# Layer 3's attention: the last products of two tensors move from GpSimd to VectorE, with new task orders

### What does this kernel compute?

```python
ln_out = _ln(hidden_states, ln_w, ln_b)
q  = _ln(_fp8_linear_pertensor(ln_out, wq, wq_scale, q_in_scale).reshape(b, s, g, hpg, d), qln_w, qln_b)
k  = _ln(_fp8_linear_pertensor(ln_out, wk, wk_scale, k_in_scale).reshape(b, s, g, d), kln_w, kln_b)
v  = _fp8_linear_pertensor(ln_out, wv, wv_scale, v_in_scale).reshape(b, s, g, d)
core = _gqa(q, k, v).reshape(b, s, nh * d)
qx = _ln(_fp8_linear_pertensor(ln_out, wqx, wqx_scale, qx_in_scale).reshape(b, s, g, hpg, d), qxln_w, qxln_b)
kx, vx = jnp.split(jnp.einsum('bsi,oi->bso', cond, w_kv_x), 2, axis=-1)
kx = _ln(kx.reshape(b, sc, g, d), kxln_w, kxln_b)
xout = _gqa(qx, kx, vx.reshape(b, sc, g, d)).reshape(b, s, nh * d)
catq = _div_clamp_fp8(jnp.concatenate([core, xout], axis=-1), proj_smooth)
return jnp.einsum('bsi,oi->bso', catq, wproj) * (proj_in_scale * proj_w_scale)
```

### What was edited?

In both passes the task `quantise` runs on VectorE and no longer on GpSimd. In the own pass it is an add over 128x1024 values, a subtraction over 128x256 and one over 128x768; in the cross pass one subtraction over 128x256. The semaphore between the two halves of the rounding falls away in the own pass. There VectorE centers one unit of heads where it centered two, and GpSimd five where it centered four. Both lists of tasks are replaced by others with the same tasks.

```diff
-    OWN_HERE, CROSS_HERE = (1, 4), (2,)
+    OWN_HERE, CROSS_HERE = (2,), (2,)
...
     OWN_ORDER = [
...
-        ("p", "project", 1), ("c", "center here", 1), ("p", "keep", 1), ("a", "turn", 0), ("c", "center", 2),
...
-        ("r", "quantise", 0), ("a", "turn", 1), ("p", "statistics", 2), ("a", "turned", 1), ("c", "turn", 0),
...
+        ("a", "turn", 0), ("c", "center here", 2), ("p", "keep", 1), ("p", "project", 1), ("c", "center", 1),
...
+        ("a", "exponential", 3), ("a", "maximum", 3), ("a", "apply", 1), ("a", "scale", 1), ("r", "quantise", 0),
...
     CROSS_ORDER = [
...
-        ("a", "round", 2), ("r", "quantise", 0), ("c", "affine", 2), ("a", "output", 1), ("a", "scale", 3),
...
+        ("r", "quantise", 0), ("a", "turned", 0), ("p", "project", 0), ("a", "exponential", 1),
...
-            magic_ready = sem("magic_ready")
...
-                    def quantise(b, k):
-                        if own:
-                            pool.wait_ge(magic_ready, at_batch(b, 1, 1))
-                            nc.gpsimd.tensor_tensor(value16[:, :, :, :], value16[:, :, :, :], magic[:, :, :, :], ALU.add)
-                            nc.gpsimd.drain()
...
-                    steps(pool, {("p", "inverse"): inverse, ("c", "center"): center, ("r", "quantise"): quantise})
+                    pool.wait_ge(consts_in, 16 * len(loads))
+                    steps(pool, {("p", "inverse"): inverse, ("c", "center"): center})
...
+                    def quantise(b, k):
+                        if own:
+                            v.drain()
+                            v.tensor_tensor(value16[:, :, :, :], value16[:, :, :, :], magic[:, :, :, :], ALU.add)
+                            v.drain()
+
+                            wait(dve, values_projected, at_batch(b, M, -M))
+                            v.tensor_tensor(cols(mats.xqx, b).rearrange("p (c n) -> p c n", c=2),
+                                            value16[:, 3, :, :], magic[:, 3, :, :], ALU.subtract)
+                            v.tensor_tensor(xq[:, parity(b), :, :, :], value16[:, 0:3, :, :],
+                                            magic[:, 0:3, :, :], ALU.subtract).then_inc(xq_ready, 1)
+                        else:
+                            q = parity(b)
+                            dve.wait_ge(ctx_high, at_batch(b, 1, 1))
+                            v.tensor_tensor(ctx_parts[:, q, 1, :, :], ctxs[:, q, :, :],
+                                            ctx_parts[:, q, 0, :, :].bitcast(F32), ALU.subtract).then_inc(ctx_split, 1)
```

More of the change, by code:

```diff
@@ L2607 @@
         ("a", "maximum", 1), ("r", "value", 0), ("a", "scores", 1), ("p", "statistics", 0), ("a", "exponential", 1),
-        ("p", "project", 1), ("c", "center here", 1), ("p", "keep", 1), ("a", "turn", 0), ("c", "center", 2),
-        ("p", "project", 2), ("a", "turned", 0), ("a", "normalise", 1), ("r", "turn", 1), ("a", "next weights", 0),
[3 rows of a table removed]
[L2613 to L2617, removed]
[3 rows of a table removed]
-        ("p", "statistics", 5), ("a", "next weights", 3), ("c", "affine", 3), ("p", "inverse", 0),
-        ("a", "output", 2), ("p", "deviation", 0), ("c", "affine", 4), ("c", "turn", 5), ("a", "add", 0),
-        ("c", "affine", 5), ("a", "output", 3),
+        ("a", "turn", 0), ("c", "center here", 2), ("p", "keep", 1), ("p", "project", 1), ("c", "center", 1),
+        ("r", "turn", 1), ("a", "turned", 0), ("a", "normalise", 1), ("p", "project", 2), ("a", "next weights", 0),
[3 rows of a table added]
+        ("a", "normalise", 2), ("p", "keep", 3), ("a", "scores", 3), ("a", "next weights", 1), ("a", "turn", 2),
[3 rows of a table added]
+        ("a", "round", 1), ("c", "affine", 1), ("a", "next weights", 2), ("a", "apply", 2), ("p", "statistics", 3),
[3 rows of a table added]
+        ("p", "statistics", 5), ("a", "next weights", 3), ("a", "scale", 3), ("p", "inverse", 0), ("a", "output", 2),
+        ("p", "deviation", 0), ("c", "affine", 4), ("c", "turn", 5), ("a", "add", 0), ("c", "affine", 5),
+        ("a", "output", 3),
     ]
@@ L2626 @@
         ("a", "scores", 0), ("a", "exponential", 0), ("a", "maximum", 0), ("c", "project values", 0),
-        ("c", "keep values", 0), ("a", "normalise", 0), ("c", "center", 0), ("c", "project values", 1),
-        ("r", "value", 0), ("a", "scores", 1), ("a", "maximum", 1), ("c", "keep values", 1), ("a", "turn", 0),
-        ("a", "exponential", 1), ("c", "center here", 2), ("p", "project", 0), ("p", "keep", 0),
[14 rows of a table removed]
+        ("c", "keep values", 0), ("a", "normalise", 0), ("c", "project values", 1), ("c", "center", 0),
+        ("c", "keep values", 1), ("a", "maximum", 1), ("a", "scores", 1), ("r", "value", 0), ("a", "turn", 0),
+        ("r", "quantise", 0), ("a", "turned", 0), ("p", "project", 0), ("a", "exponential", 1),
+        ("c", "center here", 2), ("a", "apply", 0), ("p", "keep", 0), ("a", "normalise", 1), ("p", "project", 1),
[13 rows of a table added]
     ]
@@ L3089, in magic_task @@
                         round_fp8_magic16(nc, *(t[:, :, :, :].rearrange("p k c n -> p (k c n)")
-                                                for t in (value16, exponent, magic))).then_inc(magic_ready, 1)
+                                                for t in (value16, exponent, magic)))
+                    def quantise(b, k):
[13 more added lines that the diff above has]
+                                            ctx_parts[:, q, 0, :, :].bitcast(F32), ALU.subtract).then_inc(ctx_split, 1)
                     def statistics(b, r):
@@ L3170, in _ @@
                              ("a", "maximum"): maximum, ("a", "normalise"): normalise,
-                             ("a", "round"): round_task, ("a", "add"): add}
+                             ("a", "round"): round_task, ("a", "add"): add, ("r", "quantise"): quantise}
                     if own:
```

### What does the profiler show before the change?

How to read it: one execution, slowest core, us unless ns; L and a number is a source line. 1 busy time by engine, 2 the same in 40 slices (tenths; PEclk the granted TensorE clock), 3 DMA queues, 4 the chain that set the end, 5 groups by cost and what they waited for, 6 DMA issues and landing times. The chain is left out here.

```text
span 2970.3 us, 46347 instructions
## 1 busy us (share of the span) xinstructions
PE 2299.3 (77%) x14574; PEld 1684.4 (57%) x14574; DVE 1884.8 (63%) x3739; ACT 1496.7 (50%) x3353; POOL 1513.7 (51%) x1487
## 2 busy tenths in 40 slices
PE   4887233685897567589558888885999996899997
PEld 2333012344655334278437767764888885788885
DVE  3777387565445445355568888875787885666565
ACT  0667252572120036334358777864777784444443
POOL 5442001630000243167257777763888893788882
PEclk9999665797998779879879999997999998899999
DMA  5232100443040223323220000001000000234343
GB/s 127 63 89 65 50 0 30 131 142 140 4 168 8 65 55 92 75 83 94 57 76 1 0 0 0 0 29 51 6 5 5 5 1 18 79 114 114 104 112 91
DMA packets 119750, 174.63 MB, mean 59 GB/s; under 512 B 25389, under 2 KB 79693, under 8 KB 116383
## 3 DMA queue, kind: packets, MB, share of 16 engines
q1 hardware_dynamic: 119583, 172.53, 20.4%
HBM read 122.49 MB, written 11.48 MB: 45 GB/s over the span
## 5 line engine op out<-in xcount | busy, mean ns | idle before, releaser
L478 DVE TENSOR_REDUCE a_mraw<-a_first_ps 128x4 f32<-128x1024 f32 (+1 forms) x256 | 310.6, 1222 | 150.2 <-PE a_first_ps L329 149.8
L386 ACT ACTIVATE a_et<-a_second_ps 128x1024 f32<-128x1024 f32 x256 | 262.4, 1025 | 163.5 <-PE a_second_ps L347 161.3
L2820 POOL TENSOR_SCALAR a3x_raw<-a3x_raw,a3x_mu,a3x_dev 128x128 f32<-128x128 f32 x320 | 286.2, 906 | 4.8 <-issue 4.8
L2820 POOL TENSOR_SCALAR a3o_raw<-a3o_raw,a3o_mu,a3o_dev 128x128 f32<-128x128 f32 x256 | 231.9, 917 | 4.8 <-issue 4.8
L1669 DVE TENSOR_TENSOR f3e_hidden_low<-f3e_hidden,f3e_hidden_high 128x512 fp32r<-128x512 f32 x96 | 119.8, 1247 | 124.8 <-ACT f3e_hidden_high L1627 124.5
L1538 POOL TENSOR_TENSOR f3e_product<-f3e_silu,f3e_up 128x512 f32<-128x512 f32 x96 | 143.3, 1495 | 71.2 <-PE f3e_u_ps L1554 44.2
L364 PE MATMUL a_o_ps<-a_et,a_vt 128*32 128x256 f32 x2048 | 169.0, 403 | 7.0 <-ACT a_osb L416 5.7
L347 PE MATMUL a_second_ps<-a_qs,a_ks 64*128 64x256 bf16 (+2 forms) x896 | 118.7, 300 | 63.0 <-ACT a_et L386 53.9
L329 PE MATMUL a_first_ps<-a_ks,a_qs 64*128 64x256 bf16 (+2 forms) x1280 | 122.8, 267 | 20.6 <-DMA a_ks<-a_parts 10.4
L347 PEld LDWEIGHTS a_second_ps<-a_qs,a_ks 64*128 64x128 bf16 (+1 forms) x896 | 42.2, 96 | 164.7 <-ACT a_et L386 128.5
L1620 ACT ACTIVATE f3e_silu<-f3e_g_ps 128x512 f32<-128x512 f32 x96 | 57.5, 599 | 145.4 <-PE f3e_g_ps L1554 140.2
(11 more groups left out here) (547 smaller groups left out, 6964.0 us busy)
## 6 DMA issues: line engine op xcount, KB each, us to landing
f_w<-in_f_w SPq DMA_DIRECT2D x16, 1216.0 KB, 8.5
a_qs<-a_parts SPq DMA_DIRECT2D x144, 128.0 KB, 2.4
f_raw<-in_f_w SPq DMA_DIRECT2D x60, 256.0 KB, 3.3
a_ks<-a_parts SPq DMA_DIRECT2D x96, 128.0 KB, 2.5
f3e_spread<-f3e_shares SPq DMA_DIRECT2D x64, 192.0 KB, 3.0
f2e_spread<-f2e_shares SPq DMA_DIRECT2D x36, 256.0 KB, 3.4
f3e_spread<-f3e_shares SPq DMA_DIRECT2D x64, 128.0 KB, 3.0
f_raw<-in_f_w SPq DMA_DIRECT2D x60, 128.0 KB, 3.3
```

Source lines behind the costliest of these rows:

```text
L386: self.nc.scalar.activation(self.et[:, g % self.WAVES_HELD, :, :], self.second_ps[:, :, :], ACT.Exp, scale=self.scale).then_inc(self.e_rea ...
L478: v.tensor_reduce(out, self.first_ps[:, g % 2, :, :].rearrange("p u (c n) -> p u c n", n=N), AX.X, ALU.max).then_inc(self.max_taken, 1)
L2820: mm = nc.gpsimd.tensor_scalar(head, head, mu[:, h:h + 1], dev[:, h:h + 1], ALU.subtract, ALU.mult)
```

### How long did it take before?

| | before |
|---|---|
| median of 3 runs, us | 2976.89 (2973.78 to 2979.11) |
| profiled execution, us | 2972.09 |
| its span, us | 2970.3 |
| TensorE busy over the span, us | 2299.3 (77%) |
| VectorE busy, us | 1884.8 (63%) |
| ScalarE busy, us | 1496.7 (50%) |
| GpSimd busy, us | 1513.7 (51%) |

### What did the forecast say?

Helpers' waits bound the own pass (about 13% to be had), a full TensorE the cross pass (zero gain). VectorE's 3.7 us less against 2.2 more, counted as 1.5 to 2 us over 16 batches, gave 2951 us, range 2925 to 2977.

### What happened to the run time?

Run time went down by 1.2%.

| | before | after |
|---|---|---|
| median, us (4 runs each) | 2975.34 | 2938.74 |
| lowest to highest, us | 2968.94 to 2979.11 | 2936.58 to 2940.66 |
| span of the profiled execution, us | 2970.3 | 2936.1 |
| start of the own pass to its last sum into X, us | 559.5 | 531.2 |
| from there to the last sum of the cross pass, us | 473.2 | 466.6 |

The ratio of after to before is 0.9878, 95% interval 0.9861 to 0.9895: 36.6 us less between the medians. The two profiled spans differ by 34.2 us, and that splits up: 28.3 us in the own pass, 6.6 us from its end to the end of the cross pass, 1.9 us before the own pass, and 2.6 us given back after the cross pass. The stretches are read from the first row normalisation (tile `a3o_xs`) and the last sums into `X`.

The account below looks back on a forecast made before the run.

Parts of the forecast that it names:

- The main cause: Own pass: VectorE's centering unit takes 3.99 us beside GpSimd's rounding product, the other 1.10; unit and product both go away.
- The price of the products on VectorE: Own pass: the rounding products moved to VectorE cost it 0.9 + 0.3 + 0.8 us and drains, about 2.2 us per batch.
- The centering that was to cost 3.7 us less per batch: Own pass: VectorE centers one unit instead of two, and the remaining one should cost about 1.1 us: 3.7 us less.
- the mean that the sum used: Own pass, VectorE before: eight centerings of 599 ns on average, 4.8 us per batch.
- The step that was right in its total and wrong in its reason: Own pass: VectorE's net saving of 1.5 us per batch counted as 1.5 to 2 us on the path, 24 to 32 us.
- The step that failed: Cross pass: TensorE busy 49.78 of 50 us, so helpers' gains cannot move the end: zero gain.
- The forecast's strongest way to the other side: Cross pass: TensorE waits for VectorE's context split, 0.7 us per batch; with no own-pass gain 2988 us; slower: chance 0.14.
- GpSimd's load: Own pass: GpSimd loses three products per batch, the widest 2.17 us, and gains four centerings; the two about cancel.

### Why was the prediction right, and where its sum was not?

**The whole.** 2951 us was forecast, 2925 to 2977, faster with chance 0.72; 2938.74 was measured, 36.6 us less than before. The side and the range held. The gain is nearly half as large again as the some 25 us that the likeliest time amounted to: the forecast gave nothing to the cross pass and took the low end of its estimate for the own pass, 24 to 32 us.

**The main cause**, in the own pass (28.3 of the 34.2 us between the two traces): GpSimd's elementwise products over two tensors stopped VectorE while they ran. Four centerings took VectorE 3.99 us beside them and 1.10 without, single ones up to 2252 ns; after the change none takes over 430. With the products alone moved to VectorE, the old order and two centering units kept, the kernel took 2957.93 us against 2970.60, and the own pass 15.4 us less. With one 1.96 us add that nothing reads put back on GpSimd in the changed kernel the time rose by 28.5 us (26.0 in the own pass of the trace), with a power of 2.33 us that does not stop VectorE by 15.7 (16.2). The shorter instruction costs more, and over another wait: with the add TensorE's waits for VectorE's roundings in the own pass rise from 0.7 to 24.2 us and those for GpSimd's centerings only from 9.8 to 11.3, while the power raises the latter to 26.4 and the former to 1.0. So a single instruction per batch that stops VectorE costs nearly all of the 26.0 us by that stop.

**The price of the products on VectorE** was forecast as about 2.2 us per batch; they take 1.94. The centering that was to cost 3.7 us less per batch costs 5.3 - 1.4 = 3.9 us less in the stretch from 1700 to 1940 us. The units of 3.99 and 1.10 us that were set side by side as one batch's belong to two: the other unit of the first took 1.25 us, and the held-up unit changes between about 4.0 and 2.5 us from batch to batch, which the mean that the sum used covers. A gain that the forecast left out: the normalisation of the probabilities had been held up as well, and four of them per batch became 0.6 us shorter.

**The step that was right in its total and wrong in its reason**: it took the relief of VectorE to be worth 1.5 to 2 us per batch on the path, 24 to 32 us. The own pass did gain 28.3 us, but the relief alone gave 15.4, since the old order then made TensorE wait for the next link instead: for the normalised probabilities 5.5 us in 300 where it had been 12.7, for their turned copy 16.3 where it had been 9.3. Part of the 15.4 us, by an estimate at most 8, is TensorE's clock, which fell to half after some of the held-up batches; the forecast, which read the clock as about full, had no such term. The other 13 us came with the new order, which the forecast had not priced. It gives them only after the move: with the new order and the products still on GpSimd the kernel took 2991.76 us, 0.63% more than before. Taking one centering unit off VectorE in the old order gave nothing further (2957.55 us, own pass 546.1 us against 544.1).

**The step that failed**: the cross pass was set at zero because TensorE is busy 49.78 of 50 us there. With the change in the cross pass alone the kernel took 2965.87 us against 2974.99, ratio 0.9978 (0.9962 to 0.9994). The busy share hid a wait of TensorE's weight loads for ScalarE's exponentials, 9.7 us in 280, which is gone, and 1690 instructions instead of 1669 fit into 250 us. That this wait was the cause is not shown: the same change also ended a hold-up of VectorE there, one rounding step per batch of 0.79 us instead of 0.43 beside GpSimd's split of the context. The forecast's strongest way to the other side, that splitting the context on VectorE would make TensorE wait in the cross pass, did not happen.

**GpSimd's load** was said to about cancel. It does, per batch: three products of 4.5 us together against four centerings of 0.98 us each. That it may not grow the forecast did not say: 2.33 us more per batch on GpSimd cost 15.7 us.

### What carries over to other kernels?

Before work is balanced between VectorE and GpSimd by their busy times, look for the same VectorE instruction at two lengths in the timeline, and at what GpSimd runs beside the long one: wide two-tensor products on GpSimd (here 128x256 to 128x1024 values) cost VectorE's time as well as their own. A shorter link in a chain of engines gave its full value here only when the order of the next links was set again, so test the move and the order apart and together. An engine that is busy 99.6% of the time may still have time to give: look at the waits of its weight loads, and count its instructions per stretch.

### What was not expected of the hardware?

**TensorE's clock fell after some of the hold-ups.** In some batches of before, TensorE stood still for 2.21 us behind the held-up VectorE, and then ran at half its clock. The timeline of TensorE, and then windows of one microsecond after such a wait in another batch (stretch, length, busy us of PE, PEld, DVE, ACT and POOL with their instructions, granted clock, DMA share, GB/s):

```profile
1719.36 1.12 PE L2929 MATMUL a3o_pt_ps<-a3o_ident,a3o_weights 128*128 128x128 f32 x4 [2.21 <-DVE a3o_weights L3131]
1720.27 2.61 PE L2949 MATMUL a3o_o_ps<-a3o_wparts,a3o_catq 128*128 128x256 bf16 x12
...
1725.76 1.47 PE L2949 MATMUL a3o_o_ps<-a3o_wparts,a3o_catq 128*128 128x256 bf16 x12
```

```profile
1902.00:1903.00 1.00, 0.00 (x0) 0.00 (x0) 0.93 (x4) 0.75 (x3) 1.00 (x2) 1.00 0.00 0
1903.00:1904.00 1.00, 0.94 (x6) 0.80 (x7) 0.81 (x4) 0.53 (x3) 1.00 (x2) 0.74 0.00 0
1904.00:1905.00 1.00, 1.00 (x7) 0.72 (x5) 0.89 (x3) 1.00 (x3) 1.00 (x2) 0.50 0.00 0
1905.00:1906.00 1.00, 1.00 (x7) 0.69 (x6) 1.00 (x6) 1.00 (x2) 1.00 (x2) 0.50 0.00 0
1906.00:1907.00 1.00, 1.00 (x5) 0.88 (x4) 0.77 (x4) 0.28 (x1) 1.00 (x2) 0.55 0.00 0
1907.00:1908.00 1.00, 1.00 (x9) 0.80 (x8) 0.79 (x2) 0.40 (x2) 0.44 (x1) 1.00 0.00 0
```

The granted clock goes from 1.00 to 0.50, that is from 2.4 to 1.2 GHz, and twelve products take 2.61 us where they otherwise take 1.47. Not every such wait is followed by a fall. Of the six waits of 2.21 to 2.29 us between 1590 and 1910 us four were, and two were not, the longest among them; after it the twelve products took 1.47 us:

```profile
1781.08 0.66 PE L2929 MATMUL a3o_pt_ps<-a3o_ident,a3o_weights 128*128 128x128 f32 x4 [2.29 <-DVE a3o_weights L3131]
```

What decides between them stays open. Three of the twelve stretches of 25 us between 1600 and 1900 us of before have a mean clock of 0.93, and five with the new order and the products still on GpSimd, where TensorE waited up to 2.6 us at a time. The kernel after, the one with the products alone moved (waits up to 1.6 us) and the one with the power (up to 1.9) have 1.00 in all twelve. By an estimate from these means, 3 x 25 x 0.07 = 5.3 us of 300, or about 8 us of the own pass, were lost to it at the most. This is part of how the move alone could gain 15.4 us, 1.0 us per batch, though TensorE's waits summed to nearly the same, 36.5 against 37.4 us in 300: by estimates from these numbers the clock gives at most 0.5 us per batch and the waits 0.2, and the rest is not accounted for.

**GpSimd's kinds of instructions differ.** Its two-tensor add stopped VectorE for all its length, the power of 128x12 or 128x24 did not, and beside its centerings, of 0.9 to 1.0 us each, four of VectorE's took the usual 1.10 us. VectorE's normalisation, whose two inputs both lie in SBUF, kept 0.69 us beside the power (at 1801.69 us) and beside the centerings (at 1902.31 us of before). The Trainium skill, page "SBUF — State Buffer", section "Who interferes with whom", has the two engines shut each other out for whole instructions where their accesses contend; for the adds the rows agree, for GpSimd's power and its centerings, which read SBUF too, no such stop shows here, and there the rows decide. The power has two inputs as well, but of few values; whether the amount of data or the operation makes the difference was not run.

**Idle time of GpSimd was not free.** It waited 28.6 us in 200 for the variances in the changed kernel, 4 us per batch, and an instruction of 2.33 us per batch still cost 15.7 us in all, about 1 us per batch: its centerings follow the variances in one chain, and TensorE waits at the end of it, 14.2 us in 300.
